# The mixing stage of a graph layer is folded into the join stage

**Profiler page.** One profiled execution on the slowest core, in us unless ns is written; L12 is line 12 of the kernel. 1 busy time (PEld: TensorE's weight loads), 2 busy tenths in 40 slices (PEclk: granted clock), 3 DMA queues, 4 the chain that ended last, 5 costly groups with the idle time before them and its releaser, 6 DMA issues. The chain is left out here.

```text
span 2935.4 us, 49484 instructions
## 1 busy us (share of the span) xinstructions
PE 2298.1 (78%) x11249; PEld 1705.6 (58%) x11250; DVE 1850.4 (63%) x3950; ACT 1031.9 (35%) x2749; POOL 1416.0 (48%) x1406
## 2 busy tenths in 40 slices
PE   4899999866668888888888888888655439999900
PEld 4677777622246656565656656655555438888800
DVE  4444444358878778777776787777567524444455
ACT  0111111100055445545444455444456413333300
POOL 0000000060047888887887788876047552222266
PEclk9899999879989889889888999988855559999955
DMA  3112222275436666667666667665399924444499
GB/s 137 49 64 72 64 71 72 82 259 169 159 93 184 185 173 188 190 181 198 191 190 193 181 195 203 190 186 168 124 306 208 179 59 146 143 145 147 130 338 370
DMA packets 231062, 482.93 MB, mean 165 GB/s; under 512 B 49540, under 2 KB 75652, under 8 KB 230824
## 3 DMA queue, kind: packets, MB, share of 16 engines
q0 software_dynamic: 85936, 274.85, 33.4%
q1 hardware_dynamic: 134752, 196.94, 22.2%
q10 hardware_dynamic: 10136, 8.39, 0.9%
HBM read 367.68 MB, written 112.37 MB: 164 GB/s over the span
## 5 line engine op out<-in xcount | busy, mean ns | idle before, releaser
L654 POOL DMA_INDIRECT arena<-v_table,idx x832 | 991.4, 1192 | 440.7 <-PE ps L1676 221.1
L1676 PE MATMUL ps<-arena 128*128 128x260 f32 x3328 | 961.8, 436 | 16.6 <-DVE ps L1241 16.4
L1676 PEld LDWEIGHTS ps<-arena 128*128 128x128 f32 x3328 | 664.9, 213 | 177.7 <-DVE arena L1244 38.7
L793 ACT ACTIVATE arena<-ps x832 | 501.9, 603 | 308.5 <-issue 187.4
L1244 DVE TENSOR_TENSOR arena<-arena 128x512 f32<-128x512 f32 x832 | 560.0, 674 | 0.0
L1487 PE MATMUL ps<-arena 128*128 128x24 bf16 (+4 forms) x1994 | 398.9, 330 | 93.1 <-DMA arena<-q_table 78.9
L1487 PEld LDWEIGHTS ps<-arena 128*128 128x128 f32 (+1 forms) x1994 | 268.3, 192 | 225.2 <-issue 92.4
L1492 PE MATMUL ps<-ident,arena 128*128 128x128 f32 x1128 | 213.5, 307 | 176.1 <-DVE arena L1357 118.8
L1492 PEld LDWEIGHTS ps<-ident,arena 128*128 128x128 f32 x1128 | 151.5, 160 | 196.5 <-DVE arena L1357 123.0
L630 POOL TENSOR_SCALAR ag<-ag 128x1 f32<-128x1 f32 x49 | 10.7, 219 | 488.3 <-DVE ag L1029 488.3
L694 POOL DMA_INDIRECT arena<-xn_table,e_idx x105 | 99.2, 945 | 281.1 <-PE ps L1492 261.7
(11 more groups left out here) (263 smaller groups left out, 3434.4 us busy)
## 6 DMA issues: line engine op xcount, KB each, us to landing
y_table<-arena SPq DMA_DIRECT2D x105, 256.0 KB, 2.5
arena<-in_x SPq DMA_DIRECT2D x98, 256.0 KB, 2.8
arena<-v_table,idx POOLq DMA_INDIRECT x832
v_table<-arena SPq DMA_DIRECT2D x49, 260.0 KB, 2.9
agg<-arena SPq DMA_DIRECT2D x49, 260.0 KB, 3.4
arena<-agg SPq DMA_DIRECT2D x49, 260.0 KB, 7.4
x_mix<-arena SPq DMA_DIRECT2D x49, 256.0 KB, 2.7
arena<-x_mix SPq DMA_DIRECT2D x49, 256.0 KB, 11.0
```

The lines of the kernel that those rows point to most:

```text
L654: pool.indirect_dma_start(vg[:, v * U + i, :], None, v_table, bass.IndirectOffsetOnAxis(ap=idx[:, j, i:i + 1], axis=0))\
L793: act.activation(halves(fin[:, bass.ds(room, DH)], HALF), halves(ps[:, bass.ds(room, 2 * D)], D)[:, :, 0:HALF], ACT.Copy).then_inc(s("act_ ...
L1676: return pe.matmul(sums[h], hot[:, i // V, i % V, :], vg[:, b * U + i, h * HALF:(h + 1) * HALF], start=False, stop=(i == U - 1), skip_grou ...
```

**Starting point.**

- median of 3 runs: 2937.3 us (2928.68 to 2940.39)
- the profiled execution: time, span of its core: 2937.26 us, 2935.4 us
- mean granted TensorE clock: 0.857
- TensorE matmul / weight load busy: 78% / 58%
- VectorE, ScalarE, GpSimd busy: 63%, 35%, 48%
- bytes moved by DMA: 482.93 MB, mean 165 GB/s

**Task.**

```python
xn = _layernorm(x)
x = x + gnn(xn, src, dst, ...) + mix(xn, ...)
x = x + ffn(_layernorm(x))          # top 2 of 8 experts
# mix, 8 heads, 32 features per head:
q_prime = elu(q @ random_matrix) + 1
k_prime = elu(k @ random_matrix) + 1
kv = einsum('shd,shf->hdf', k_prime, v)
z = einsum('shd,hdf->shf', q_prime, kv)
normalizer = einsum('shd,hd->sh', q_prime, k_prime.sum(0))
z = z / (normalizer[..., None] + 1e-6)
mix = z.reshape(s, 512) @ W_out + b_out
```

**Change tried.** The mixing stage and the table `x_mix` are gone. The edge stage starts as soon as `g_mat` is ready. The join loads, beside the aggregate, the query features and x of each tile. The key sums stand in an array of eight columns (`key_cols`), so one product gives the eight normalizers of each token (128x8), with tokens on partitions; they are inverted together with the softmax sums, spread over 256 columns by ScalarE (`wide`), turned by TensorE into the layout of the query features, and multiplied in by VectorE. TensorE multiplies by `g_mat` and adds b_out as three bf16 parts with a product of ones in the same PSUM group; VectorE adds the result in a second addition. The stages of a tile are spread over several turns of the loop.

```diff
-    x_mix = nc.dram_tensor("x_mix", (NP, D), F32, kind="Internal").ap()
...
-            def mix_store(t, j):
-                sp.wait_ge(s("mx_out"), t + 1)
-                sp.dma_start(rows(x_mix, t), xm[:, j, :]).then_inc(s(f"mx_st{j}"), 16)
-
-            def mix(t, j, r):
-                if later(t, 4):
-                    sp.wait_ge(s(f"mx_st{j}"), r * 16)
-                sp.dma_start(xm[:, j, :], rows(x, t)).then_inc(s(f"mx_x{j}"), 16)
-                sp.dma_start(qf[:, j], rows(q_table, t).rearrange("p (c t) -> p c t", c=2)).then_inc(s(f"mx_q{j}"), 16)
-                if later(t, 3):
-                    mix_store(t - 3, (j + 1) % 4)
-            turns(sp, mix, NT, 4)
-            for t in range(NT - 3, NT):
-                mix_store(t, t % 4)
-            for j in range(4):
-                sp.wait_ge(s(f"mx_st{j}"), quarter(j))
...
                 sp.dma_start(da[:, j, :], rows(agg, t)).then_inc(s(f"jn_in{j}"), 16)
-                sp.dma_start(dx[:, j, :], rows(x_mix, t)).then_inc(s(f"jn_in{j}"), 16)
+                sp.dma_start(dq[:, j], rows(q_table, t).rearrange("p (c t) -> p c t", c=2)).then_inc(s(f"jn_in{j}"), 16)
+                sp.dma_start(dx[:, j, :], rows(x, t)).then_inc(s(f"jn_in{j}"), 16)
...
+            pool.wait_ge(s("qf_st0"), 16 * (NT // 2 + 1))
+            pool.wait_ge(s("qf_st1"), 16 * (NT // 2))
...
-            def mix(t, slot, r):
-                act.wait_ge(s("mx_norm"), t + 1)
-                wait_past(act, s("mx_qn"), t, 2)
-                act.activation(norm[slot], bank[slot][:, 0:2 * P], ACT.Copy, bias=1e-6).then_inc(s("mx_n1"), 1)
-            turns(act, mix)
...
-            act.wait_ge(s("mx_out"), NT)
+            act.wait_ge(s("g_out"), 2)
...
-            for t in range(NT):
-                divided(t)
+            def widened(t):
+                act.wait_ge(s("jn_den"), 3 * t + 3)
+                if t >= 2:
+                    act.wait_ge(s("jn_b"), t - 1)
+                act.activation(wide[:, t % 2, :].rearrange("p (h d) -> p h d", d=HD),
+                               r_den[:, t % PLACES, H:2 * H].unsqueeze(2).broadcast_to([P, H, HD]), ACT.Copy).then_inc(s("jn_wide"), 1)
+            widened(0)
+            divided(0)
+            for t in range(NT + 2):
+                if t + 1 < NT:
+                    widened(t + 1)
+                if t + 1 < NT:
+                    divided(t + 1)
...
-            dve.memset(ks_diag, 0.0).then_inc(s("g_zero"), 1)
+            dve.memset(key_cols[:], 0.0).then_inc(s("g_zero"), 1)
...
-                    last = dve.tensor_scalar(ks_diag[r_, c, r_], ones[r_, r_], ks_acc[r_, c:c + 1], None, ALU.mult)
+                    last = dve.tensor_copy(key_cols[r_, c, 4 * c + b:4 * c + b + 1], ks_acc[r_, c:c + 1])
...
-            def mix(t, j, r):
-                slot = j % 2
-                dve.wait_ge(*past(f"mx_x{j}", (r + 1) * 16))
-                dve.tensor_tensor(xm[:, j, :], xm[:, j, :], bo_all[:], ALU.add).then_inc(s("mx_b"), 1)
-                dve.wait_ge(s("mx_n1"), t + 1)
-                dve.reciprocal(norm[slot], norm[slot]).then_inc(s("mx_n2"), 1)
-                dve.wait_ge(s("mx_n2"), t + 1)
-                wait_past(dve, s("mx_mm"), t, 2)
-                dve.tensor_tensor(qn[slot], qf[:, j], norm[slot].rearrange("p (c t) -> p c t", c=2), ALU.mult)\
-                    .then_inc(s("mx_qn"), 1)
-                if later(t, 1):
-                    mix_out(t - 1, (j - 1) % 4)
-
-            def mix_out(t, j):
-                dve.wait_ge(s("mx_b"), t + 1)
-                dve.wait_ge(s("mx_mm"), t + 1)
-                dve.tensor_tensor(xm[:, j, :], xm[:, j, :], bank[2 + j % 2], ALU.add).then_inc(s("mx_out"), 1)
-            turns(dve, mix, NT, 4)
-            mix_out(NT - 1, 0)
...
+            def bias_parts():
+
+                links_b = 0
+                dve.memset(b_parts[:], 0.0).then_inc(s("bo_split"), 1)
+                for i in range(3):
+                    r_ = slice(32 * i, 32 * i + 1)
+                    dve.wait_ge(s("bo_split"), 1 + links_b)
+                    dve.tensor_copy(b_parts[r_, :], bo_all[r_, :]).then_inc(s("bo_split"), 1)
+                    links_b += 1
+                    if i < 2:
+                        dve.tensor_copy(b_round[:], bo_all[:]).then_inc(s("bo_split"), 1)
+                        dve.wait_ge(s("bo_split"), 2 + links_b)
+                        dve.tensor_tensor(bo_all[:], bo_all[:], b_round[:], ALU.subtract).then_inc(s("bo_split"), 1)
+                        links_b += 2
+
+            def lowered(t):
+                j = t % PLACES
+                dve.wait_ge(*past(f"jn_in{j}", 48 * (t // PLACES + 1)))
+                dve.tensor_scalar_max(r_den[:, j, 0:H].rearrange("p (i h) -> p i h", i=2), halves(da[:, j, :], HALF)[:, :, D // 2:], 1e-16)\
+                    .then_inc(s("jn_den"), 1)
+                dve.wait_ge(s("jn_n"), t + 1)
+                dve.tensor_scalar(r_den[:, j, H:2 * H], bank[5][:, 2 * P:2 * P + H], 1e-6, None, ALU.add).then_inc(s("jn_den"), 1)
+
             def inverted(t):
                 j = t % PLACES
-                dve.wait_ge(*past(f"jn_in{j}", 32 * (t // PLACES + 1)))
-                dve.tensor_scalar_max(r_den[:, j, :].rearrange("p (i h) -> p i h", i=2), halves(da[:, j, :], HALF)[:, :, D // 2:], 1e-16)\
-                    .then_inc(s("jn_den"), 1)
-                dve.wait_ge(s("jn_den"), 2 * t + 1)
+                dve.wait_ge(s("jn_den"), 3 * t + 2)
                 dve.reciprocal(r_den[:, j, :], r_den[:, j, :]).then_inc(s("jn_den"), 1)
 
-            def join(t):
+            def shared(t):
+                dve.wait_ge(s("jn_b"), t + 1)
+                if t >= 2:
+                    dve.wait_ge(s("jn_mm"), t - 1)
+                dve.tensor_tensor(qn[:, t % 2], dq[:, t % PLACES], bank[5][:, 0:2 * P].rearrange("p (c t) -> p c t", c=2), ALU.mult)\
+                    .then_inc(s("jn_qn"), 1)
+
+            def gathered_in(t):
                 j = t % PLACES
                 dve.wait_ge(s("jn_m"), t + 1)
-                dve.tensor_tensor(halves(dx[:, j, :], D // 2), halves(da[:, j, :], HALF)[:, :, 0:D // 2], halves(dx[:, j, :], D // 2), ALU.add).then_inc(s("jn_x"), 1)
+                dve.tensor_tensor(halves(dx[:, j, :], D // 2), halves(da[:, j, :], HALF)[:, :, 0:D // 2], halves(dx[:, j, :], D // 2), ALU.add)\
+                    .then_inc(s("jn_xa"), 1)
+
+            def mixed_in(t):
+                j = t % PLACES
+                dve.wait_ge(s("jn_xa"), t + 1)
+                dve.wait_ge(s("jn_mm"), t + 1)
+                dve.tensor_tensor(dx[:, j, :], dx[:, j, :], bank[6 + t % 2], ALU.add).then_inc(s("jn_x"), 1)
+
+            def seen(t):
                 dve.wait_ge(s("jn_x"), t + 1)
-                dve.bn_stats(bn[:], dx[:, j, :]).then_inc(s("jn_bn"), 1)
+                dve.bn_stats(bn[:], dx[:, t % PLACES, :]).then_inc(s("jn_bn"), 1)
+
+            def spread_of(t):
                 dve.wait_ge(*past("jn_bn", t + 1))
                 dve.bn_aggr(ag2[:, t % 2, :], bn[:]).then_inc(s("jn_ag"), 1)
...
-            inverted(0)
-            for t in range(NT):
-                if t + 1 < NT:
-                    inverted(t + 1)
-                join(t)
-                if t:
+            bias_parts()
+            for t in range(-2, NT + 1):
+                if 0 <= t < NT:
+                    gathered_in(t)
+                if t + 2 < NT:
+                    lowered(t + 2)
+                if 0 <= t < NT:
+                    mixed_in(t)
+                if t + 2 < NT:
+                    inverted(t + 2)
+                if 0 <= t < NT:
+                    seen(t)
+                if 0 <= t + 1 < NT:
+                    shared(t + 1)
+                if 0 <= t < NT:
+                    spread_of(t)
+                if t >= 1:
                     normal(t - 1)
...
-            def mixed(t, slot):
-                pe.wait_ge(s("mx_qn"), t + 1)
-                wait_past(pe, s("mx_out"), t, 2)
-                product(bank[2 + slot], [(qn[slot][:, c, :], g_mat[:, c, :]) for c in range(2)]).then_inc(s("mx_mm"), 1)
-
-            def mix(t, j, r):
-                slot = j % 2
-                pe.wait_ge(s(f"mx_q{j}"), r * 16 + 16)
-                wait_past(pe, s("mx_n1"), t, 2)
-                for c in range(2):
-                    last = product(bank[slot][:, c * P:(c + 1) * P], [(ks_diag[:, c, :], qf[:, j, c, :])])
-                last.then_inc(s("mx_norm"), 1)
-                if later(t, 1):
-                    mixed(t - 1, 1 - slot)
-            turns(pe, mix, NT, 4)
-            mixed(NT - 1, 0)
...
+            def key_sums(t):
+                j = t % PLACES
+                pe.wait_ge(*past(f"jn_in{j}", 48 * (t // PLACES + 1)))
+                if t == 1:
+                    pe.wait_ge(s("jn_den"), 2)
+                if t >= 2:
+                    pe.wait_ge(s("jn_qn"), t - 1)
```

(79 more changed lines are left out.)

**Effect.** The edit saved 3.5% of the run time.

| | before | after |
|---|---|---|
| median | 2937.2 us (2928.68 to 2940.39, 4 runs) | 2835.0 us (2823.46 to 2843.64, 4 runs) |
| ratio, 95% interval | | 0.9654 [0.9614, 0.9694] |
| profiled execution, its span | 2937.26 us, 2935.4 us | 2835.62 us, 2833.7 us |
| mean granted TensorE clock | 0.857 | 0.881 |
| bytes moved by DMA | 482.93 MB | 457.34 MB |

A forecast was written before the change was run, and what follows sets the result against it. The mixing stage stands alone, paced by VectorE; the join would be bounded by three resources and a TensorE-VectorE chain. 2937 - 213 saved + 76 (join 72, bias 4) = 2800 us, range 2745 to 2875.

The forecast's parts named there:

- The stage that stood alone: Mixing stage between g_mat and the edge steps: about 225 us, paced by VectorE, all goes; 213 us saved after 12 back.
- The lost lead: Start of the edge stage: the first sixteen gathered rows must arrive before the first step, 12 us back.
- The join: The join takes the mixing work: about 6.5 us a tile, 318 us for 49 tiles, 72 us more than before.
- three resources near 5 to 5.7 us a tile: In the join, DMA, VectorE and TensorE, with a chain between TensorE and VectorE, should give about 6.5 us a tile.
- The clock: TensorE in the join: wide products keep it busy enough for full clock mostly, as in the mixing stage (0.91).
- The 4 us for splitting the bias: Splitting the bias was charged 4 us on top of the join's 72 us.
- TensorE's 5 us a tile: In the join, 2.4 us a tile already busy plus some 3 us for g_mat, the turn and small products.
- VectorE's 4.6 us a tile: In the join, 3.1 us a tile grow to about 4.6 with the second addition, the multiplication and small operations.
- DMA as a limit: In the join, 128 KB of query features added per tile, 6.4 MB in all, some 34 us at 191 GB/s.
- The other side: TensorE stays at half clock: join 426 us, 180 us more, about 2950 us with serial waits; slower overall given 0.03.

**Why the prediction was right, and what it sized wrong.**

The prediction said 2800 us in a range of 2745 to 2875: a stage that stands alone goes (225 us, of which 12 come back), the join takes the work at a cost of 76 us. Measured were 2835 us, a ratio of 0.9654 [0.9614, 0.9694].

**The main cause.** The kernel is faster because no other stage computed in the time of the mixing stage: 216 us lay between the copy of g_mat and the last mixed row, and no edge step could begin. Leaving the stage out, with nothing put in the join, gave 2730 us (ratio 0.9329 [0.9295, 0.9363]), some 197 us less than before. The join then takes half of it back: 345.8 us with the new work against 250.4 before, and against 231.3 when the stage alone was left out.

**The stage that stood alone: right, 216 us for the 225 said.** Its own worth is smaller. With the gathers of the old kernel held back until the stage was over, it took 191.6 us in place of 216.1, because the rows gathered for the edge stage had used the same DMA engines (share 0.86 in its first 60 us, 0.43 without them) while VectorE's operations took as long with them as without. The Trainium skill, page "DMA: Bandwidth & Descriptors", section "Issuing engines are not separate DMA queues", says that DMAs started by any of the engines end up on the same 16 DMA engines and interleave. This trace agrees, by the two shares.

**The lost lead: 12 us said, 23 us measured.** GpSimd gathers rows for the edge tiles ahead of their use, and now it starts only as the edge stage does. VectorE waits 15 us for the rows of the first sixteen tiles, and the stretch to the first edge step grew by 13.3 us, about as said. The prediction ended there and missed the rest: the edge stage then goes at the pace of the gathers for a while, 59 steps in the first 100 us in place of 71, and its steps took 10.1 us more in all. With the gathers held back in the old kernel the same two costs appeared, 12.1 and 15.4 us, yet that kernel took only 0.24% longer, for the mixing stage got back 24.5 us.

**The join: the mechanism right, the term mis-sized.** The prediction took 6.5 us a tile, 318 us, from three resources near 5 to 5.7 us a tile and a chain between TensorE and VectorE. The step from 5.7 to 6.5 was a judgement and not worked out. Measured are 345.8 us, 7.1 us a tile. The chain is there, at 4.52 us a turn, and with half of the g_mat product and the bias product taken away the join fell to 308.8 us (by the whole kernel's ratio, 0.9589 [0.9541, 0.9636], less: 19 us). Four things made the rest:

- Late loads, which the prediction did not name. The query features are used two tiles ahead of the join, where the sums were used one tile ahead, but each load is still issued behind the stores of the tile six places back, in the same queue. SyncE waited 201 us for VectorE's normalized rows, and loads of x stood in the chain for 94 us, though once issued they landed no slower than before (median 8.4 us, 11.0 before). With the stores put one tile later, and nothing else changed, the kernel took 2804 us (ratio 0.9566 [0.9532, 0.9600]) and the join 310.0 us: 36 us less in the join, 26 us of the whole kernel by the ratios. Part of it is clock, which rose from 0.81 to 0.85 with fewer pauses.
- The clock. The prediction took the full level mostly. Granted was 0.81 on average (0.50 before): full in the regular turns, 1.2 GHz after most pauses for a load or for the routing, where the g_mat product took 3.20 us in place of 1.73. With half of the product gone the mean was 0.64 (and one turn took 4.9 us at half clock, 3.5 us at full), which ate a part of the gain. The Trainium skill, page "TensorE: Matmul & The Clock Gate", section "What's actually happening", says that the throttled state is the default and that activity releases it. The trace agrees: less work in the join went with a lower clock.
- The pauses cannot be made up. Before, a tile could pass in 2.3 us once its rows were there, less than half of the mean of 5.0 us that the DMA engines set. Now the regular turn is 4.5 us at full clock, and what a late load or a routing pause takes stays lost. This is read from the two traces; no run tried it by itself.
- The start, which the prediction did not count. From the first load to the first statistics it takes 18.0 us in place of 7.3, in part because TensorE takes the key sums of the third tile, and so waits for its loads, before the first tile's g_mat product. The stores put one tile later did not change it.

The 4 us for splitting the bias were not paid: VectorE did it in 3.9 us before the first rows of the join had arrived. That TensorE's 5 us a tile fit the measured 5.1 (250 us busy) is partly luck: 2.4 us of them had been measured at half clock and were added to work priced at full clock, and the granted clock came to lie between. VectorE's 4.6 us a tile were 4.0 (196 us busy).

**DMA as a limit: too high.** The prediction charged 34 us for 6.4 MB of query features. With 5.4 MB of them not loaded, the join was 15 us shorter and the ratio of the kernel the same (0.9659, against 0.9654). The DMA engines had been full in the join (share 1.01) and are not any more (0.83), so bytes had mostly stopped being what it waits for. One gain was not foreseen: x is read faster than the mixed rows that the kernel had written. The old kernel with its mixing stage kept and only the join's load of mixed rows turned into a load of x took 0.9947 [0.9926, 0.9969] of its time, 15 us less, with 260 GB/s in the join in place of 237. With the mixing stage left out the join, reading x too, gave 255 GB/s, and a second trace of the old join 244. Why reading x is faster stays open.

**The other side.** The way to a slower kernel was a join at half clock throughout, 426 us. The mean granted clock was 0.82 in the 328 us between the first and the last statistics, which is half clock for some 118 of them, so this risk was real in kind and did not carry.

**What stays open.** Of the 114.5 us that the new work costs in the join, 36 went with late loads, some of them as half clock behind the pauses, and 11 are the slower start. The other 68 or so are the longer turn, half clock and routing pauses together. Taking half of the product away brought 37 us, clock loss included, and no run parted the rest. The new join was traced once in each form, and two traces of the old join differ by 8 us, so these shares are rough.

**What to carry to other kernels.**

A stage whose work could be hidden elsewhere is worth what lies between its neighbours in the trace, here 216 us, but the stage that takes the work must be costed as a turn with its waits and not as a sum of busy times. When an operand is needed a tile earlier than before, move its load forward in the issuing queue too, or keep stores that wait for late results from standing in front of it: here one tile was worth 36 us in the join and 26 us of the kernel. An early start of gathers is not free, since it takes DMA time from what runs beside it; count both sides.

**What the runs showed of the hardware that I had not expected.**

- Gathering 48 tiles ahead slowed the stage beside it by 24.5 us, about as much as it gave later (27.5 us); VectorE's reciprocal took 1.75 us with the gathers and without.
- Taking half of the g_mat product and the bias product away lowered the granted clock in the join from 0.81 to 0.64; an undisturbed turn of that kernel took 3.5 us at full and 4.9 us at half clock.
- In the join, reading an input of the kernel in place of a table that the kernel wrote, with as many bytes, gave 260 and 255 GB/s in place of 237 and 244, at DMA shares of 1.00 to 1.04.
